# A four-layer decoder: another order at the end of self-attention, two waits on GpSimd, more fillers in two feed-forwards

### What is the reference?

```python
def _layernorm(x): ...                      # over the last axis, eps 1e-5
# x, ctx: (16, 128, 128). Four layers, each: self-attention or scan, cross-attention, feed-forward
x = x + L0_attn(ln(x));  x = x + L0_xattn(ln(x), ctx);  x = x + L0_ffn(ln(x))   # ffn: ternary weights, 8-bit activations
x = x + L1_attn(ln(x));  x = x + L1_xattn(ln(x), ctx);  x = x + L1_ffn(ln(x))   # ffn: the same kind, gelu
x = x + L2_attn(ln(x));  x = x + L2_xattn(ln(x), ctx);  x = x + L2_ffn(ln(x))
x = x + L3_attn(ln(x));  x = x + L3_xattn(ln(x), ctx);  x = x + L3_ffn(ln(x))

def _L1_attn_ref(x, Wq, bq, Wk, bk, Wv, bv, Wo, bo, gamma, beta):   # 16 heads of 64
    q = jnp.einsum('bsd,dhk->bshk', x, Wq) + bq
    k = jnp.einsum('bsd,dhk->bshk', x, Wk) + bk
    v = jnp.einsum('bsd,dhk->bshk', x, Wv) + bv
    scores = jnp.einsum('bqhk,bshk->bhqs', q, k) * scale
    attn = jax.nn.softmax(scores, axis=-1)
    ctx = jnp.einsum('bhqs,bshk->bqhk', attn, v)
    attn_out = jnp.einsum('bqhk,hkd->bqd', ctx, Wo) + bo
    y = x + attn_out
    return (y - mean(y)) * jax.lax.rsqrt(var(y) + 1e-3) * gamma + beta
```

### Which lines change?

GpSimd waits for the transposed x of L0x before it rounds the weights, and for that of L2x before the taps. In both ternary feed-forwards 14 fillers stand where 8 stood. In L1a the first block of fillers has 3 in place of 8, the second (5) is gone; the first half of the first sequence's projection and the third unit's transposes come ahead of the second product, and ScalarE copies the first output one step earlier and the third unit's probabilities ahead of the second output.

```diff
             root("L0x")
+            pool.wait_ge(xnt_ready.sem, xnt_ready.at("L0x"))
             for m in range(3):
                 ternary(m)
...
             root("L2x")
+            pool.wait_ge(xnt_ready.sem, xnt_ready.at("L2x"))
             pool.wait_ge(conv_loaded, 32)
...
-                keep_clock(8, PS[7])
+                keep_clock(14, PS[7])
...
-            def project1(s):
-                pe.wait_ge(ot_ready.sem, ot_ready.at(p, 2 + s))
-                for c in range(8):
+            def project1(s, h):
+                pe.wait_ge(ot_ready.sem, ot_ready.at(p, 2 * h + s))
+                for c in range(4 * h, 4 * h + 4):
                     mm = pe.matmul(PS[7][:, tok(s)], OT1[:, s, c, :], w("L1a.o", c * P, P), start=c == 0, stop=c == 7)
                 return mm
...
             transposes1(0)
             product1(0)
-            keep_clock(8, PS[7])
+            keep_clock(3, PS[7])
             transposes1(1)
-            keep_clock(5, PS[7])
+            project1(0, 0)
+            transposes1(2)
             product1(1)
-            transposes1(2)
             transposes1(3)
             product1(2)
             product1(3)
-            project1(0)
-            project1(1).then_inc(y_psum.sem, 1)
+            project1(0, 1)
+            project1(1, 0)
+            project1(1, 1).then_inc(y_psum.sem, 1)
...
             exp1(3)
+            outputs1(0)
             copies1(1)
             act.wait_ge(inverse_ready, UNITS)
             for j in range(4, 8):
                 ins = act.activation(PH[:, UNITS - 1, tok(j)], ...)
             ins.then_inc(last_scaled_act, 1)
-            outputs1(0)
+            copies1(2)
             outputs1(1)
-            copies1(2)
             copies1(3)
```

### Where does the old version spend its time?

How to read it: one execution, slowest core, us unless ns; L and a number is a source line. 1 busy time by engine, 2 the same in 40 slices (tenths; PEclk the granted TensorE clock), 3 DMA queues, 4 the chain that set the end, 5 groups by cost and what they waited for, 6 DMA issues and landing times.

```text
span 303.6 us, 4971 instructions; the slowest of 8 cores (297.5 to 303.6 us)
## 1 busy us (share of the span) xinstructions
PE 246.5 (81%) x1861; PEld 189.1 (62%) x1861; DVE 187.9 (62%) x535; ACT 133.2 (44%) x290; POOL 74.3 (24%) x76
## 2 busy tenths in 40 slices
PE   0799988984899898998849968887798796788692
PEld 0667673663786798555738645456786575488582
DVE  1468647855459914694555465964664989985133
ACT  2643545654437660153556601364538355520320
POOL 3000059200281501000100027001001647961000
PEclk9999999999599999999978995999999999586979
DMA  7999600000000000200000000020000000000000
GB/s 178 317 333 271 212 1 0 2 0 2 0 0 2 0 2 13 96 0 2 0 1 0 2 2 0 0 71 2 0 0 1 2 0 0 1 2 0 1 2 17
DMA packets 3728, 11.67 MB, mean 38 GB/s; under 512 B 756, under 2 KB 1780, under 8 KB 3320
## 3 DMA queue, kind: packets, MB, share of 16 engines
q1 hardware_dynamic: 3272, 10.98, 11.8%
q10 hardware_dynamic: 432, 0.37, 0.5%
HBM read 11.22 MB, written 0.13 MB: 37 GB/s over the span
## 4 chain that ended last, share of the span: by engine, by line
PE 47%; DVE 14%; ACT 14%; issue 12%; POOL 7%; DVEq 3%; DMA 2%; POOLq 0%; SPq 0%; ACTq 0%
PE PSA L675 8%; PE PSA L596 7%; PE PSA L720 3%; DMA W<-in_w 2%; PE PSA L731 2%; ACT KM L1214 2%; PE PSA L869 2%; ACT L1203 2%; POOL RSTD L473 2%; PE PSA L740 2%; ACT PT L1231 1%; PE PSA L914 1%; PE PSA L1087 1%; PE PSA L1022 1%; ACT PH L1224 1%
## 5 line engine op out<-in xcount | busy, mean ns | idle before, releaser
L596 PE MATMUL PSA<-ONES 128*128 128x128 f32 x430 | 62.0, 301 | 0.3 <-DVE X L1520 0.3
L596 PEld LDWEIGHTS PSA<-ONES 128*128 128x128 f32 x430 | 59.5, 217 | 1.6 <-issue 0.5
L473 POOL TENSOR_TENSOR RSTD<-VEPS,HALF 128x2 f32<-128x2 f32 x14 | 9.8, 699 | 175.2 <-DVE VEPS L1507 175.2
L675 PE MATMUL PSA<-KM,QN 128*128 128x512 f32 x64 | 32.3, 634 | 3.0 <-DVE PH L1555 1.4
L1224 ACT ACTIVATE PH<-PH 128x1024 f32<-128x1024 f32 x16 | 17.0, 1060 | 23.2 <-DVE PH L1546 16.6
L1207 ACT ACTIVATE XNT<-PSA 128x256 f32<-128x256 f32 x9 | 3.5, 384 | 52.5 <-PE PSA L607 52.5
L675 PEld LDWEIGHTS PSA<-KM,QN 128*128 128x128 f32 x64 | 11.8, 200 | 17.4 <-issue 9.8
L1203 ACT ACT_TABLE_LOAD x14 | 18.0, 1283 | 2.4 <-issue 2.2
L720 PE MATMUL PSA<-K,PH 128*128 128x128 f32 x128 | 16.4, 276 | 1.0 <-ACT PH L1224 1.0
L720 PEld LDWEIGHTS PSA<-K,PH 128*128 128x128 f32 x128 | 14.1, 141 | 4.6 <-ACT PH L1224 3.0
L607 PE MATMUL PSA<-K,XN 128*128 128x128 f32 x24 | 6.5, 341 | 12.6 <-DVE XN L1526 10.8
(11 more groups left out here) (351 smaller groups left out, 519.0 us busy)
## 6 DMA issues: line engine op xcount, KB each, us to landing
W<-in_w SPq DMA_DIRECT2D x1, 2048.0 KB, 19.1
W<-in_w SPq DMA_DIRECT2D x1, 1412.0 KB, 26.3
ROWS<-in_rows SPq DMA_DIRECT2D x1, 1260.0 KB, 13.4
W<-in_w SPq DMA_DIRECT2D x2, 512.0 KB, 23.9
W<-in_w SPq DMA_DIRECT2D x1, 768.0 KB, 9.9
W<-in_w SPq DMA_DIRECT2D x3, 256.0 KB, 22.0
V<-in_conv SPq DMA_DIRECT2D x1, 768.0 KB
W<-in_w SPq DMA_DIRECT2D x1, 640.0 KB, 6.9
```

The costliest lines, as they stand in the source:

```text
L473: pool.tensor_tensor(dst, src, HALF[:], ALU.pow).then_inc(root_ready.sem, 1)
L596: pe.matmul(bank[:, 0:P], ONES[:], ONES[:], start=True, stop=True)
L675: return pe.matmul(banks[n], QN[:, n, tok(i)], KM[:, i, 4 * h:4 * h + 4].rearrange("p r t -> p (r t)"), start=p != "L1x", stop=p != "L0a", ...
```

### How fast was the old version?

| what | value |
|---|---|
| three runs | 307.18, 317.75, 305.61 us |
| profiled execution | 305.66 us, span of its slowest core (core 1) 303.6 us |
| spans of the 8 cores | 297.5 to 303.6 us |
| busy of core 1 | TensorE 81%, VectorE 62%, ScalarE 44%, GpSimd 24% |
| granted clock of core 1, whole span | 0.93 (other cores 0.94 to 0.96) |
| core 1, 73 to 77, 77 to 79.5, 79.5 to 84 us | clock 1.00, 0.51, 0.51 |
| core 0 in the same three stretches | clock 1.00, 1.00, 1.00 |
| core 1, 156 to 160 us (second ternary feed-forward) | clock 0.50 (0.50 to 0.63 on the others) |
| core 1, 184 to 188 us | clock 0.50 (0.50 to 1.00 on the others) |
| last softmax of L1a on ScalarE | 102.88 to 103.59 us |
| normalising two tiles at 80.92 us | 0.60 us |

### What happened to the run time?

The edit saved 2.7% of the run time.

| | kernel before | kernel after |
|---|---|---|
| timed runs compared | 307.18, 305.61 us | 298.48, 298.08 us |
| ratio, 95% interval | | 0.9729 [0.9662, 0.9795] |
| span of the slowest core in the profile | 303.6 us (core 1) | 296.5 us (core 4) |
| its granted clock, whole span | 0.930 | 0.958 |

The other timed runs of both kernels (317.6 us and more before, 312.8 and more after) had a lower clock on the cores of one die and are left out. The ratio takes about 8.3 us from 306.4; the two means lie 8.1 us apart.

What follows compares the result with a forecast made beforehand. TensorE and the hand-overs to it were taken to set the time, its clock low in places. Savings of 2.1 + 1.8 + 1.7 = 5.6 us of 307.2 gave about 301.5 us, range 298.5 to 304.0.

Steps and rivals of the forecast that it cites:

- Self-attention's end: Last unit of self-attention: fewer fillers and the new order end the projection near 113.9 us instead of 116.0, 2.1 us less.
- The feared wait for ScalarE in the new order: Self-attention's end: waiting for ScalarE's copies splits the new order; one alternative in the 6 us, 308 us rival, no separate chance.
- GpSimd's wait at the third cross-attention: Third cross-attention: holding back GpSimd's products cuts normalising two tiles from 2.49 us towards 0.60, taking 1.8 us off the path.
- GpSimd's wait at the first cross-attention: First cross-attention: fillers gate the transposes, so holding GpSimd back gains nothing.
- The clock: TensorE's clock drops: longer filling and the shorter stall keep some away, 1.7 us for all drops on the slowest core.
- the shorter stall: Stall at 181 us: shortening it, with longer filling, should keep some clock drops away; counted within the 1.7 us.

### Why was the prediction right in its direction and mechanisms, and short on the clock?

- **The main cause, in numbers.** The change makes the kernel 2.7% faster (about 8.3 us of 306.4) through three independent parts that add up. Alone, the waits on GpSimd gave a ratio of 0.9917, the reordered end of self-attention 0.9925, the added fillers 0.9888; the savings sum to 0.0083 + 0.0075 + 0.0112 = 0.0270, and the whole change measured 0.0271. Each of the three is known to 0.003 or 0.004 only, so that the match is this close is luck. About half of the gain is work or waiting taken off every core's path (2.2 us at self-attention's end, 1.9 at the third cross-attention). The other half, 4.2 us, is what is left: it comes with falls of TensorE's clock that no longer happen on the cores that were slowest, worth 2.2 to 2.3 us each at two places, and holds whatever the fillers of the second feed-forward give.

- **Self-attention's end: forecast 2.1 us less, measured 2.23** (33.36 us where it took 35.59, from the inverse root that GpSimd takes ahead of it to the one behind it). Laying the new order out unit by unit from the rows gave it. With the fillers cut and the old order kept, TensorE idled 0.83 us waiting for ScalarE's copies and the part took 34.25 us: cutting fillers gives 1.3 us and the order 0.9. The feared wait for ScalarE in the new order did not come.

- **GpSimd's wait at the third cross-attention: forecast 1.8 us less, measured 1.9** (23.8 us from root to root, where cores without a fall of the clock took 25.7). Normalising two tiles takes 0.6 us in place of 2.49 once GpSimd's products come later. Before, each tile took about as long as one product (1.24 us each, 3.71 for three). The products started first, by 0.07 us, and were not slowed (3.72 us once they come later). The Trainium skill, "SBUF — State Buffer", section "SBUF: two separate sides", says that GpSimd and a VectorE instruction that runs in a two-port mode or reads two SBUF inputs share a pair of ports as an exclusive lock, and the one that comes second blocks for the whole of the other's instruction. The trace agrees with such a lock (2.49 us beside the products, 0.60 without); that the normalisation ran in a two-port mode no run here shows.

- **GpSimd's wait at the first cross-attention: forecast nothing, measured nothing.** The part takes 24.25 us with and without it; the fillers on TensorE end no earlier than the normalisation there (on the slowest core before, at 43.1 and 42.6 us).

- **The clock: forecast 1.7 us for all falls together, and this is the step that failed, by its size.** On the core that was slowest before, two falls went, of 2.3 us (52.72 against 50.4 us on undisturbed cores, first feed-forward and self-attention) and 2.2 us (27.92 against 25.7, third cross-attention): 4.5 us; over the timed runs 4.2 us of the gain are left for the clock. The forecast took the first fully (2 us) and then discounted it for the other cores; but the time is that of the slowest core, and in the profile before the three longest spans (303.6, 302.1 and 300.7 us) belong to the three cores whose clock had fallen fully at one of the two places. It also gave the shorter stall no price of its own. The sum came to 5.6 us (which makes 301.6 us of 307.2, not 301.5) where 8.3 were measured, so the forecast leaned to a gain within 2% (0.51) over the larger one that came (0.46), and the runs of 298.1 and 298.5 us lie at the low end of the forecast range (298.5 to 304.0) or just under it, though the ratio times the 307.18 us of before gives 298.9.

- **That the falls were caused, not drawn by chance, the runs show by counting cores.** Over five kernels with 8 fillers in the first feed-forward, 18 of 40 profiled cores were more than 1 us above the fastest core of their kernel from the root ahead of that feed-forward to the root behind self-attention, two to five in each. Over three kernels with 14 fillers, none of 24 was (at most 0.36 us above). With the rest of the change in place and the fillers of the first feed-forward alone put back to 8, two cores of eight fell again (51.6 and 51.8 us against 48.2). At the third cross-attention, 16 of 32 cores were above 26 us without GpSimd's wait, and with it all 32 took 23.79 to 23.81.

Two stages of core 3 before show the second fall (columns: window, length, busy us and instructions of TensorE, its weight loads, VectorE, ScalarE, GpSimd, then TensorE's granted clock):

```profile
181.00:184.00 3.00, 2.11 (x8) 1.83 (x9) 2.41 (x2) 0.38 (x1) 3.00 (x3) 0.57 0.00 0
184.00:188.00 4.00, 4.00 (x9) 2.28 (x9) 0.92 (x2) 0.94 (x2) 2.09 (x2) 0.50 0.00 0
```

The same stages of core 4 after, which is about 4 us further on in its work:

```profile
181.00:184.00 3.00, 3.00 (x8) 1.24 (x7) 1.98 (x3) 0.18 (x1) 3.00 (x3) 1.00 0.00 0
184.00:188.00 4.00, 3.34 (x8) 1.17 (x7) 3.95 (x4) 1.93 (x2) 1.90 (x2) 1.00 0.00 0
```

Why one core falls and its neighbour, with the same instructions, does not, stays open. At the end of the first feed-forward TensorE had idled 2.50 us between fillers and transposes on a core that fell, and just as long on one that did not (2.51 us, and its 18 fillers after the feed-forward took 2.25 us and not 4.19). The Trainium skill, "TensorE: Matmul & The Clock Gate", section "What's actually happening", says that activity is looked at in windows that run free of the kernel's start. The traces fit it, as 2 to 5 cores of eight fell in each profile with 8 fillers, but they do not single it out.

- **What stays open: the price of the second feed-forward's fillers.** From the root of the second cross-attention to that of the linear attention, cores took 41.45 us on average with 14 fillers there (24 cores) and 41.85 with 8 (40 cores). The slow cases were 42.6 us on 4 of 24 and 43.4 on 8 of 40. With 8 put back there alone the whole kernel's ratio was 0.98 [0.9725, 0.9875], which can't be told from 0.9729. The traces tell more. On all twelve slow cores the loss of 1.45 to 1.7 us comes before those fillers begin: the 28 fillers of the cross-attention ahead take 4.86 to 5.26 us at the low level, where they take 3.29 on all 52 others, and hold back the feed-forward's first transposes. The added fillers neither cause nor prevent that. Behind the last inverse root inside the feed-forward, slow cores took 6.6 us with 14 fillers and 7.5 with 8, which is the difference between 42.6 and 43.4; over all cores it was 6.9 against 7.2. What that is worth to the whole kernel is not shown.

### What carries over to other kernels?

Where the slowest of eight cores sets the time, price a fall of TensorE's clock at its full cost on the core that falls, not at the average: here two falls of 2.2 to 2.3 us, both on the slowest core, stand for half of the gain. At the end of the first feed-forward, filling TensorE's wait up to about 1.2 us from its end kept the clock on all 24 cores, while stopping 2.5 us from it lost it on 18 of 40. Fillers placed where real work could stand cost their own time, so bring work forward first (a half projection took the place of fillers) and keep GpSimd's bulk work away from a short VectorE step that everything waits for.

### What did the runs show of the hardware that was not expected?

- A VectorE normalisation of 128x128 float32 values from SBUF to SBUF took 1.27 to 1.30 us beside GpSimd's products and 0.34 to 0.35 without, at the third cross-attention; reductions of 128x1024 values from PSUM took 1.2 us both beside GpSimd's scaling and without it.
- Once the clock has fallen, the fillers meant to raise it block the real work: 18 took 4.19 us at the low level (2.25 at the high one) and held the next transposes back for 2 us after their input was there.
- The starts differ by more than some gains: the eight cores after reach the first cross-attention's root 36.9 to 38.2 us after the first root, the eight before 35.9 to 37.7, in a part that the change does not touch.
